# Stacking and turning the next batch's q and k ahead of the output projection, and ending the layer normalisation on ScalarE

## The edit

The tail of the second attention now stacks the next batch's tile 0 before the last heads' output is copied and turned, tile 1 before the splits of the output, and both are copied out around those splits; tiles 2 and 3 are stacked between the projections. ScalarE no longer copies out tile t - 1 inside `stack` of tile t: the callers do. In the second layer the turning of tile 0 moves in front of the last projection, and the idle matmuls there are divided otherwise. In all three normalisations of a batch the epsilon, the power and -mean x rstd are GpSimd's, and the scaling becomes a ScalarE activation with scale and bias; a bank of PSUM is released by the variance, no longer by the scaled tile.

```diff
-IDLE_HEAD, IDLE_TAIL, IDLE_FFN = 10, 4, 4
+IDLE_HEAD, IDLE_STACK, IDLE_TAIL, IDLE_FFN = 6, 6, 4, 4
-SUM_BANKS = ((0, 1, 2, 3), (4, 5, 2, 3), (0, 1, 5, 0))
+SUM_BANKS = ((0, 1, 2, 3), (4, 5, 2, 3), (0, 1, 5, 7))
...
 # GpSimd, rstd_of(i)
                         pool.wait_ge(*var_done[i].at(b, t + 1))
-                        pool.tensor_tensor(out=rstd[:, t:t + 1], in0=mv[:, t, 1:2], in1=neg_half[:],
-                                           op=ALU.pow).then_inc(rstd_done[i].sem, 1)
+                        pool.tensor_scalar(out=rstd[:, t:t + 1], in0=mv[:, t, 1:2], scalar1=EPS, scalar2=None,
+                                           op0=ALU.add).then_inc(rstd_put[i].sem, 1)
+                        pool.wait_ge(*rstd_put[i].at(b, 2 * t + 1))
+                        pool.tensor_tensor(out=rstd[:, t:t + 1], in0=rstd[:, t:t + 1], in1=neg_half[:],
+                                           op=ALU.pow).then_inc(rstd_put[i].sem, 1)
+                        pool.wait_ge(*rstd_put[i].at(b, 2 * t + 2))
+                        pool.tensor_scalar(out=shift[:, t:t + 1], in0=mv[:, t, 0:1], scalar1=rstd[:, t:t + 1], scalar2=-1.0,
+                                           op0=ALU.mult, op1=ALU.mult).then_inc(rstd_done[i].sem, 1)
...
 # ScalarE
+                def norm(i, t):
+                    act.wait_ge(*rstd_done[i].at(b, t + 1))
+                    act.activation(x_all[:, b * NT + t, 0:C], x_all[:, b * NT + t, 0:C], ACT.Identity, bias=shift[:, t:t + 1],
+                                   scale=rstd[:, t:t + 1]).then_inc(normed[i].sem, 1)
+
+                def norm_split(i, n):
+                    norm(i, 0)
+                    for t in range(1, NT):
+                        norm(i, t)
+                        split_hi(b, n, t - 1)
+                    split_hi(b, n, NT - 1)
...
+                    ahead = l == 1 and not last
+                    if ahead:
+                        stack(b + 1, 0, 0)
                     oT_copy(NG - 1)
-                    for t in range(NT):
+                    if ahead:
+                        stack_out(b + 1, 0, 0)
+                        stack(b + 1, 0, 1)
+                    for t in (0, 1):
                         split_hi(b, ("o0", "o1")[l], t)
+                    if ahead:
+                        stack_out(b + 1, 0, 1)
+                    for t in (2, 3):
+                        split_hi(b, ("o0", "o1")[l], t)
+                    if ahead:
+                        for t in (2, 3):
+                            stack(b + 1, 0, t)
+                            stack_out(b + 1, 0, t)
 
                 attention(0)
-                for t in range(NT):
-                    split_hi(b, "x1", t)
+                norm_split(0, "x1")
...
                 attention(1)
-                if not last:
-                    for t in range(NT):
-                        stack(b + 1, 0, t)
-                    stack_out(b + 1, 0, NT - 1)
+                for t in range(NT):
+                    norm(2, t)
...
 # VectorE, norm()
-                        then(dve.bn_aggr(out=mv[:, t, :], in_=stats[:, t, :]))
-                        dve.tensor_scalar(out=mv[:, t, 1:2], in0=mv[:, t, 1:2], scalar1=EPS, scalar2=None,
-                                          op0=ALU.add).then_inc(var_done[i].sem, 1)
-                        if t >= 1:
-                            scale_tile(i, t - 1)
+                        dve.bn_aggr(out=mv[:, t, :], in_=stats[:, t, :]).then_inc(var_done[i].sem, 1)
                         if i < 2 and t >= 2:
                             split_lo(b, ("x1", "x2")[i], t - 2)
-                        if i == 2 and not last:
-                            stack(b + 1, 0, t)
-                    scale_tile(i, NT - 1)
+                        if i == 2 and not last and t < 2:
+                            stack(b + 1, 0, t + 2)
+                        if i == 2 and not last and t == 2:
+                            k_copy(b + 1, 0, NT - 1)
...
 # VectorE, end of attention(): the same order as ScalarE's
+                    if ahead:
+                        stack(b + 1, 0, 0)
                     normalise(NG - 1)
-                    for t in range(NT):
+                    for t in (0, 1):
+                        split_lo(b, ("o0", "o1")[l], t)
+                    if ahead:
+                        stack(b + 1, 0, 1)
+                    for t in (2, 3):
                         split_lo(b, ("o0", "o1")[l], t)
...
 # TensorE, head of attention(1)
                             product(ps[:, bank + 1, 0:256], t, wqkv_s[1], 512, 256, bqkv_r).then_inc(qkv[1].sem, 1)
-                        for t in range(NT):
-                            if t == NT - 1:
+                            if t == 2:
+                                pe.wait_ge(*lo["x2"].at(b, NT))
+                                stack_tr(b, 1, 0)
+                        for t in range(1, NT):
+                            stack_tr(b, 1, t)
+                            if t < NT - 1:
                                 pe.wait_ge(*roped[1].at(b, NT - 1))
-                                keep_clock(0, IDLE_HEAD)
-                            stack_tr(b, 1, t)
+                                keep_clock(0, IDLE_STACK)
                         keep_clock(0, IDLE_HEAD)
...
 # TensorE, ahead of the scores
+                    if l == 0 and b >= 1:
+                        pe.wait_ge(*var_done[2].at(b - 1, 2))
                     pe.wait_ge(*q_out[l].at(b, NT))
...
 # TensorE, tail of attention()
+                    ahead = l == 1 and not last
+                    if ahead:
+                        stack_tr(b + 1, 0, 0)
                     o_transposes(NG - 1)
...
                     for t in range(NT):
                         split_tr(b, name, o_sb, o_put[l].at(b, NG), t)
+                        if ahead and t == 1:
+                            stack_tr(b + 1, 0, 1)
                     for t in range(NT):
+                        if ahead and t >= 2:
+                            stack_tr(b + 1, 0, t)
                         pe.wait_ge(*lo[name].at(b, t + 1))
...
                         if bank in SUM_BANKS[2 * l][:t]:
-                            pe.wait_ge(*normed[2 * l].at(b, SUM_BANKS[2 * l].index(bank) + 1))
+                            pe.wait_ge(*var_done[2 * l].at(b, SUM_BANKS[2 * l].index(bank) + 1))
                         product(ps[:, bank, 0:C], t, wo_s[l], 0, C, (None, bout_r)[l]).then_inc(proj[l].sem, 1)
-                        if l == 1 and t >= 1 and not last:
-                            stack_tr(b + 1, 0, t - 1)
...
-                    if l == 1 and not last:
-                        keep_clock(6, IDLE_TAIL)
-                        stack_tr(b + 1, 0, NT - 1)
+                    if ahead:
                         keep_clock(6, IDLE_TAIL)
```

More of the change, by code:

```diff
@@ L194, in build @@
         rstd = sb("rstd", [P, NT])
+        shift = sb("shift", [P, NT])
         phase1 = ExitStack()
@@ L337, in build @@
         var_done, rstd_done = (staged(n, NT, NT, NT) for n in ("var", "rstd"))
+        rstd_put = staged("rstd_put", 2 * NT, 2 * NT, 2 * NT)
         normed = [signal(f"normed{i}", NT) for i in range(3)]
@@ L341, in build @@
         logits, logit_kept = signal("logits", 1), signal("logit_kept", 1)
-        DVE_STEPS = 10 * NT
+        DVE_STEPS = 7 * NT
         dve_step = signal("dve_step", DVE_STEPS)
@@ L679, in stack @@
                     act.activation(kk[:, :, :, 2 * HD:3 * HD], kb, ACT.Copy).then_inc(st_hi[l].sem, 1)
-                if t >= 1:
-                    stack_out(b, l, t - 1)
             def stack_out(b, l, t):
@@ L699, in attention @@
                             act.wait_ge(made.sem, MADE)
-                        for t in range(NT):
-                            split_hi(b, "x2", t)
+                        norm_split(1, "x2")
                         for t in range(NT):
@@ L706, in attention @@
                             stack(b, 1, t)
+                            if t >= 1:
+                                stack_out(b, 1, t - 1)
                         stack_out(b, 1, NT - 1)
@@ L785, in _ @@
                 stack(0, 0, t)
+                if t >= 1:
+                    stack_out(0, 0, t - 1)
             stack_out(0, 0, NT - 1)
@@ L974, in norm @@
                             split_lo(b, ("x1", "x2")[i], t)
[L975 to L982, removed]
                 def attention(l):
```

## The program it belongs to

```python
x = layernorm(x + attn0(x))     # 4 key/value heads, rotary, |i - j| <= 64, att = q k^T / 4 + sink, softmax, @ wo
x = layernorm(x + ffn0(x))      # silu(x @ wg * sg) * (x @ wu * su), 1024 wide, then @ wd * sd; int8 weights
x = layernorm(x + attn1(x))     # 16 heads, bias, rotary, causal, softmax, @ w_out + b_out
x = layernorm(x + moe(x))       # shared expert + the 2 best of 16 experts, 176 wide, weighted by sigmoid scores

def layernorm(x, eps=1e-05):
    m = mean(x, -1); v = var(x, -1)
    return (x - m) / sqrt(v + eps)
```

## Where the time went without the edit

| what | before |
|---|---|
| median of 3 runs (lowest to highest) | 991.26 us (986.41 to 991.8) |
| profiled execution, its span | 984.98 us, 983.2 us |
| mean granted TensorE clock, share of full speed | 0.915 |
| TensorE matmul busy | 827.2 us (84%) |
| VectorE busy | 576.9 us (59%) |
| ScalarE busy | 466.4 us (47%) |
| GpSimd busy | 328.0 us (33%) |

### Profiler output for the unedited kernel

The page is one execution under the profiler, slowest core; times in us unless marked ns, Lnnn a source line. Parts: engine busy times, 40 slices in busy tenths (PEclk is TensorE's granted clock), DMA queues, the critical chain, the costliest instruction groups (busy, mean ns, idle before and its releaser), DMA issues. The chain is left out here.

```text
span 983.2 us, 15485 instructions
## 1 busy us (share of the span) xinstructions
PE 827.2 (84%) x5541; PEld 640.2 (65%) x5554; DVE 576.9 (59%) x1477; ACT 466.4 (47%) x1016; POOL 328.0 (33%) x534
## 2 busy tenths in 40 slices
PE   6997889979888898896979987978899639999946
PEld 3775766657567665674766666757665539889935
DVE  5544568467256583664376547345673477689924
ACT  3372453754532556563433754623537227555503
POOL 6762401322532024144400330624103237255521
PEclk9697979989989799899998989979799759999979
DMA  8039000000000000000000000000150512245452
GB/s 228 2 26 234 19 1 1 2 1 3 23 1 1 1 2 2 1 5 20 1 0 1 2 1 1 2 1 1 60 207 2 133 38 104 77 140 152 146 198 86
DMA packets 34625, 47.26 MB, mean 48 GB/s; under 512 B 9948, under 2 KB 27998, under 8 KB 33688
## 3 DMA queue, kind: packets, MB, share of 16 engines
q1 hardware_dynamic: 25184, 20.29, 8.8%
q0 software_dynamic: 6656, 23.27, 7.3%
q10 hardware_dynamic: 2712, 2.73, 0.8%
HBM read 20.09 MB, written 18.69 MB: 39 GB/s over the span
## 5 line engine op out<-in xcount | busy, mean ns | idle before, releaser
L1012 DVE TENSOR_REDUCE negmax<-ps 128x2 fp32r<-128x512 f32 (+4 forms) x304 | 176.4, 628 | 47.8 <-PE ps L1315 45.7
L745 ACT ACTIVATE prob<-ps 128x448 f32<-128x448 f32 (+2 forms) x320 | 150.9, 524 | 52.1 <-PE ps L1328 49.5
L1315 PE MATMUL ps<-kT,qT 128*128 128x256 f32 (+4 forms) x512 | 149.7, 369 | 0.0
L1328 PE MATMUL ps<-qT,kT 128*128 128x192 f32 (+4 forms) x512 | 119.2, 318 | 10.1 <-ACT prob L745 5.3
L564 POOL TENSOR_TENSOR carry_p<-neg_half 128x1 f32<-128x1 f32 x80 | 16.4, 205 | 320.4 <-ACT prob L745 320.4
L1328 PEld LDWEIGHTS ps<-qT,kT 128*128 128x128 f32 x512 | 79.6, 189 | 45.9 <-ACT prob L745 34.4
L569 POOL TENSOR_SCALAR_AFFINE_SELECT prob<-prob 128x512 f32<-128x512 f32 (+1 forms) x192 | 109.5, 598 | 0.0
L645 ACT ACTIVATE xT<-ps 128x256 fp32r<-128x256 f32 x96 | 35.6, 382 | 134.2 <-PE ps L1209 133.6
L1315 PEld LDWEIGHTS ps<-kT,qT 128*128 128x128 f32 x512 | 94.3, 198 | 2.9 <-issue 0.3
L1342 PE MATMUL ps<-prob,v_aug 128*32 128x256 f32 (+4 forms) x1024 | 76.0, 403 | 12.5 <-POOL prob L569 12.0
L547 POOL TENSOR_TENSOR rstd<-mv,neg_half 128x1 f32<-128x1 f32 x48 | 30.4, 632 | 125.0 <-DVE mv L963 125.0
(11 more groups left out here) (205 smaller groups left out, 1775.5 us busy)
## 6 DMA issues: line engine op xcount, KB each, us to landing
xs_sb<-slot_x SPq DMA_DIRECT2D x47, 129.0 KB
slot_x<-zeros SPq DMA_DIRECT2D x1, 6016.0 KB, 35.0
w_sb<-in_w POOLq DMA_DIRECT2D x4, 1408.0 KB, 11.5
w_sb<-in_w POOLq DMA_DIRECT2D x5, 704.0 KB, 9.1
x_all<-in_x SPq DMA_DIRECT2D x4, 512.0 KB, 5.1
w_sb<-token_y SPq DMA_DIRECT2D x2, 1024.0 KB, 11.3
w_sb<-token_y ACTq DMA_DIRECT2D x2, 1024.0 KB, 12.3
out<-y_all SPq DMA_DIRECT2D x4, 512.0 KB, 2.9
```

Of the source, the lines that this page charges most:

```text
L745: act.activation(prob[:, part % PROB_BUFS, j, 0:n], ps[:, 3 + i % 3, 0:n], ACT.Exp, scale=SCALE).then_inc(exped[l].sem, 1)
L1012: dve.tensor_reduce(out=negmax[:, t, s * GH + j * mh:s * GH + (j + 1) * mh], in_=ps[:, k % 3, 0:mh * n].rearrange("p (h n) -> p h n", n=n) ...
L1315: ins = pe.matmul(dst[:, jj, :], qT[:, h // 2, t * P:(t + 1) * P], kT[:, k_block(h), k0:k0 + n], start=False, stop=True, skip_group_check= ...
L1328: ins = pe.matmul(ps[:, 3 + item % 3, col:col + n], kT[:, k_block(h), kt * P:(kt + 1) * P], qT[:, h // 2, q0:q0 + n], start=True, stop=Tru ...
```

## On the chip

The edit saved 3.2% of the run time.

The kernel after takes 958.53 us (median of ten runs, 955.73 to 971.42), the kernel before beside it 991.53 us: a ratio of 0.968, with a 95% interval from 0.965 to 0.972. That is 33.0 us less. The profiled execution of after took 958.26 us, with a span of 956.5 us; the two profiled executions are 26.7 us apart.

The account below looks back on a forecast made before the run. Where the change acts, the prediction took the kernel to be bound by chains between engines, not by one busy engine. Terms of 12 + 8 + 4 = 24 us, of which 21 us were kept, gave 970 us, between 957 and 983.

Parts of the forecast that it names:

- the batch ends: At three batch boundaries: tiles 0 and 1 ahead of the projection free 8.0 us, about half given back; 4 us each, 12 us.
- the second layer's head: First turning moves ahead of the last projection, so the chain of copies starts earlier: 2 us in each of four batches, 8 us.
- the normalisations: Twelve normalisations: VectorE sheds scaling and epsilon, rate per tile improves, delay behind the last tile grows; 4 us net gain.
- What should come back as a lower clock: Over the whole kernel: of the 24 us, some returns as lower granted clock or later waits, so 21 us kept.
- The way to slower: ScalarE's bias-and-scale function forces table switches around twelve normalisations: 31 us, ending near 1001 us; slower by over 0.5%: chance 0.04.

## Looking back

### Why the prediction was right in its direction and range, and wrong in where the time comes from

I forecast 970 us, 957 to 983, by a sum of 12 us at the batch ends, 8 us at the second layer's head and 4 us in the normalisations, less 3 us that would come back. The kernel took 958.5 us. The terms were these.

**The second layer's head: 8 us forecast, 24.8 us measured; the main cause, and the step that was sized worst.** The head is the stretch from the second layer's first qkv product to its first score mask, in which TensorE turns q and k of four tiles. With this part of the change alone on the kernel before (tile 0 turned in front of the last projection, six idle matmuls behind each later tile) the kernel took 967.1 us against 991.9 us, three quarters of the 33.0 us gained. I had counted 2 us per batch for the earlier start of a chain of copies, and that was about right: in the second batch tile 1 is turned 1.9 us sooner after the head's start. But I had read only where the first turning stands, not how long the later ones take, and the clock's fall behind them was no term of my sum. Before, in that batch, TensorE's granted clock was 1.00 as the turning began, and TensorE waited 1.72 us for ScalarE behind tile 0 and again behind tile 1; as tile 1 was turned the clock fell to 0.50, the lower of its two levels (1.2 instead of 2.4 GHz), the eight turnings of q took 1.94 us instead of 1.00 us, and each further tile came later. Of the 6.6 us by which this batch's head became shorter, 4.7 us lie behind the start of tile 1's turning. With the change the gaps are filled, first by the last projection and then by idle matmuls, and the clock is 1.00 through all four heads, which take 94.5 us instead of 122.4 us. The Trainium skill says of this in "TensorE: Matmul & The Clock Gate", section "A second HAM failure mode: psum-queue depth-cycling", that in one measured kernel frequent small idle times between groups of matmuls let the clock swing between its two levels; this trace agrees, with 0.79 to 0.83 as the mean of the four heads before and 1.00 where the gaps are filled.

Moving tile 0 alone gave 975.2 us: the clock held behind tile 0 and, in three of the four heads, fell behind tile 1. That kernel takes the clock apart from the gap. With the gap of 1.72 us behind tile 1 open in every head, the stretch from tile 1's turning to the mask took 13.4 us where the clock fell and 11.7 us where it held. Before, the same instructions had taken 15.6 us in the second batch, so the clock alone accounts for 3.9 of its 6.6 us, the earlier start for 1.9, and the other division of the idle matmuls for what is left. Spreading the idle matmuls alone gave 984.7 us: the clock fell while tile 1 was turned, behind the gap at tile 0, where no idle matmul stands. The two gains, 16.7 and 7.3 us, come to 24.0 us, nearly the 24.8 us of both together.

**The batch ends: 12 us forecast, 2.7 us in the two traces; this step failed.** From the last weighted sum to the next batch's first mask the three ends took 64.6 us before and 61.9 us after. I had said that two tiles stacked and turned ahead of the output projections free 8 us per end, 4.0 us each, and that half comes back. In the second batch's end the first projection begins 9.2 us behind the last weighted sum instead of 4.9 us: the early tiles delay it by 4.2 us, about the half that I gave back. But from there to the mask it takes 11.9 us instead of 16.7 us, so only 4.8 us were freed and not 8. One reason is that the tiles' turnings had stood 3.3 to 3.4 us apart, woven into the projections, and not 4.0. The traces show two more. First, tiles 2 and 3 wait for VectorE's subtraction, which now stands behind a projection's normalisation and behind ScalarE's copy out of the tile before; TensorE's waits for the stacked q grow from 4.2 to 12.9 us over the span, and the turnings of the last two tiles start 4.0 us apart. Second, the turning of tile 1 lies in front of the last splits (the copies of the output in two parts), at the lower clock. Busy time by slice at this end, after (stretch, length, busy us of TensorE, its weight loads, VectorE, ScalarE and GpSimd with instruction counts, granted TensorE clock, DMA share, GB/s):

```profile
379.77:383.77 4.00, 1.93 (x8) 1.13 (x8) 2.10 (x7) 2.50 (x7) 0.00 (x0) 0.50 0.00 0
383.77:387.77 4.00, 4.00 (x20) 4.00 (x21) 0.65 (x2) 2.12 (x4) 0.00 (x0) 0.50 0.00 0
```

For eight microseconds the clock is 0.50, and ScalarE waits for tile 1 before it can copy the last two splits, on which the projections hang:

```profile
385.60 1.02 ACT L690 ACTIVATE qT<-ps 128x1024 fp32r<-128x1024 f32 x1 [2.85 <-PE ps L1281]
```

This chain is read from the trace; no run took it apart. What the clock costs here can be read beside it. The whole second end before, after, and with the second layer's head put back on the kernel after, which leaves this end's instructions as they are:

```profile
391.01:412.60 21.59, 15.57 (x96) 12.78 (x97) 13.02 (x42) 12.48 (x25) 2.62 (x4) 0.84 0.00 1
377.79:398.85 21.06, 16.67 (x91) 14.52 (x93) 10.24 (x32) 13.04 (x25) 3.42 (x10) 0.69 0.00 1
393.41:412.71 19.30, 14.86 (x92) 13.31 (x93) 9.81 (x30) 11.74 (x23) 3.22 (x9) 0.82 0.00 0
```

At 0.82 this end is 2.3 us shorter than before, at 0.69 half a microsecond; in neither is it 4 us. Why the clock stays down longer in one than in the other isn't shown. With the stacking ahead put back alone the kernel took 965.4 us, but from 958.7 to 970.5 us, so what it is worth beside the rest stays open. Without the scaling on ScalarE it shows no gain: head and stacking together took 969.4 us, the head alone 967.1 us.

**The normalisations: 4 us forecast, 10.9 us measured beside the rest.** With epsilon and scaling put back on VectorE the kernel took 969.4 us. The rate did improve and the delay behind the last tile did grow, as I had said: the stretch with the first normalisation is 4.5 us longer in all, with the scaling at 0.60 us on ScalarE behind three GpSimd operations, against 0.41 us on VectorE. What I hadn't counted lies behind. The wait ahead of the second layer's head is 3.0 us shorter in all, and the heads then start at the full clock: over a head's first 5 us it is 1.00 in all 12 heads of the three traces with the new normalisation, and 0.66 to 0.70 in 13 of the 20 heads of the five with the old one. And the batch ends with the stacking ahead take 61.9 us, with the old normalisation 66.0 us. Not all of the 10.9 us need be the normalisation's: in the two traces 3.6 us of the difference lie in the first layer's attentions, whose time varies with the clock from one execution to the next.

**What should come back as a lower clock: true at the batch ends, wrong over the whole.** I kept 3 us for that and for later waits. At the three ends the mean granted clock fell from 0.84 to 0.68 to 0.74, but in the heads it rose to 1.00, and over the span from 0.915 to 0.923.

**The way to slower didn't happen.** Table switches for the bias-and-scale function would have cost 31 us; the kernel after has ten table loads, as before. The Trainium skill says in "ScalarE: Activation LUTs", section "Table sets: the hidden batching unit", that cheap functions such as identity lie in every set of tables; the ten loads agree.

**The range held by errors that went opposite ways:** beside the head's 24.8 us, 8.6 us are left (967.1 to 958.5 us) for the batch ends and the normalisations together, where I had counted 16 us; the head gave 17 us more than I had counted. That the time lies within the range, 1.5 us above its lower end, is to that extent luck.

### What to carry to other kernels

Where TensorE turns tiles one by one and waits for another engine between them, read the granted clock slice by slice before counting the chain: here the second layer's head became 7.0 us shorter per batch (122.4 to 94.5 us over four) where the chain alone had looked worth 2 us, and the clock's fall behind gaps of 1.7 us cost 3.9 us in the batch looked at. The first gap is the place to fill: closing it alone brought 16.7 us (the earlier start included), idle matmuls behind the later tiles alone 7.3 us, where the clock was already down when they began. Real work pulled into the gap, such as an independent projection, fills it at no cost of its own.

Taking work ahead of a tail pays only as far as it doesn't delay that tail (4.2 us here) and the rest of the work isn't stretched: count the spacing of the tiles that are left, and what waits behind the early ones on the same engine.

### What the runs showed of the hardware that I had not expected

The same attention of the first layer, with the same instructions, takes from 41.3 to 44.5 us from its first mask to its last weighted sum, by whether and how long the clock falls on the way. Busy time by slice, third batch of after and of the kernel with the stacking ahead put back (stretch, length, busy us of TensorE, its weight loads, VectorE, ScalarE and GpSimd with instruction counts, granted TensorE clock, DMA share, GB/s):

```profile
424.00:428.00 4.00, 3.39 (x45) 2.12 (x42) 0.27 (x1) 3.08 (x7) 2.59 (x7) 1.00 0.01 2
428.00:432.00 4.00, 4.00 (x36) 3.98 (x36) 0.24 (x1) 1.69 (x4) 3.69 (x8) 1.00 0.43 135
432.00:436.00 4.00, 3.80 (x46) 2.41 (x44) 0.44 (x2) 3.26 (x7) 1.40 (x4) 1.00 0.00 0
```

```profile
430.00:434.00 4.00, 3.39 (x40) 2.26 (x33) 0.00 (x0) 3.04 (x7) 2.59 (x7) 1.00 0.01 3
434.00:438.00 4.00, 4.00 (x31) 4.00 (x30) 0.00 (x0) 1.30 (x4) 3.26 (x7) 0.78 0.44 135
438.00:442.00 4.00, 4.00 (x28) 2.65 (x27) 0.68 (x2) 1.58 (x4) 0.00 (x0) 0.50 0.00 0
```

TensorE is busy for 3.39 of 4.00 us ahead of it in both, and only in the second does the clock fall. In that execution it happens in all three batches that follow another (44.1 us each), against 42.5, 41.6 and 41.4 us after: 6.8 us. It isn't a trait of what was put back there, since the kernel before with only tile 0's turning moved shows 44.1 us in the same three batches, with the old normalisation and the old batch end, and the kernel before itself shows 41.3, 41.3 and 42.1 us. What decides it was not tried; a difference of a few microseconds between two kernels can hold such falls.
